# Row maxima spread over 19 steps of a pipelined attention loop, and turned values copied out by ScalarE

## What was changed

Five things change together.

- The maxima of units 18 to 31 are no longer taken in steps 0 to 13 but in steps 0, 1, 3, 4, 6, 7, 9, 10, 12, 13, 15, 16, 17 and 18. The relative scores of the second half (`relative(11)` to `relative(19)`) move from steps 0 to 11 to steps 1 to 14.
- `relative_values(0, ...)` writes to the pair of banks (3, 4) or (5, 6) whose turn it is, and no longer to banks 0 and 1, which the late maxima still use. In step 17 it is split around `natural(30)`.
- The last shift is turned in step 19, and its DMA is issued behind the loads of `x` and of the first mask.
- `keep_values` moves from VectorE to ScalarE for all eight groups.
- Turned values of groups 2 and 3 go to bank 7 (before, bank 2).

```diff
-REL_BEHIND = {0: 11, 1: 12, 3: 13, 4: 14, 5: 15, 7: 16, 8: 17, 9: 18, 11: 19}
+REL_BEHIND = {1: 11, 2: 12, 4: 13, 5: 14, 7: 15, 8: 16, 10: 17, 11: 18, 14: 19}
+MAX_BEHIND = {0: 18, 1: 19, 3: 20, 4: 21, 6: 22, 7: 23, 9: 24, 10: 25, 12: 26, 13: 27, 15: 28, 16: 29, 17: 30, 18: 31}
@@ PAIRS
+    if at in PE_RV:
+        PAIRS.append(("rv", PE_RV.index(at)))
-TURN_BANK = (7, 7, 2, 2, 2, 2, 2, 7)
+TURN_BANK = (7, 7, 7, 7, 2, 2, 2, 7)
 def bank_of(what, n):
-    if what == "rv" and n < 2:
-        return 0
@@ SyncE
-            for half in range(2):
-                place_shift(1, half)
-
+            place_shift(1, 0)
             sp.wait_ge(relv_ready, 2)
             for f in range(2):
                 sp.dma_start(xb[:, 0, 4 * f:4 * f + 4, :], x[f]).then_inc(ld_x_nat, 16)
             sp.dma_start(mask_in[0], mask[0]).then_inc(ld_mask[0], 16)
+            place_shift(1, 1)
@@ TensorE, loop over q
-                if q + AHEAD == UNITS:
+                if q == 19:
                     turn_shift(2 * B - 1)
-                if q in (6, 10):
+                if q in (6, 10, 14, 18):
                     turn_values(q // G - 1)
-                if q + AHEAD < UNITS:
-                    natural(q + AHEAD)
+                if q in MAX_BEHIND and q not in PE_RV:
+                    natural(MAX_BEHIND[q])
-                if q in (14, 18, 22, 26):
+                if q in (22, 26):
                     turn_values(q // G - 1)
-                if q in PE_RV:
-                    relative_values(0, PE_RV.index(q))
+                if q == 16:
+                    relative_values(0, 0)
+                    natural(MAX_BEHIND[q])
+                if q == 17:
+                    relative_values(0, 1, (0, 1))
+                    natural(MAX_BEHIND[q])
+                    relative_values(0, 1, (2, 3))
@@ ScalarE
+            def keep_values(n):
+                act.wait_ge(pv_turned, n + 1)
+                half, b = n // 2 % 2, n % 2 * 2
+                there = pvs[:, n // 4].rearrange("p (b h) c -> p b h c", b=B)
+                run(there[:, b:b + 2, half * HH:(half + 1) * HH, :],
+                    ps[:, TURN_BANK[n], :].rearrange("p (b h c) -> p b h c", b=2, h=HH)[:, :, :, 0:VC],
+                    ACT.Copy).then_inc(pv_kept, 1)
...
-                if (q + AHEAD) % G == 0 and q + AHEAD <= UNITS:
-                    copy_shift((q + AHEAD) // G - 1)
+                if q in MAX_BEHIND and MAX_BEHIND[q] % G == 0:
+                    copy_shift(MAX_BEHIND[q] // G - 1)
+                if q == 19:
+                    copy_shift(2 * B - 1)
...
                 probabilities(q)
+                if q in (5, 9, 13, 17, 22, 26):
+                    keep_values((q + 1) // G - 1 if q < 18 else q // G - 1)
@@ GpSimd
+                if q in (3, 9):
+                    cut_shift(MAX_BEHIND[q] // G - 1)
                 keep_border(q)
-                if q + 3 < UNITS:
+
+                if q == 22:
+                    flatten(q + 2)
+                if q != 21 and q + 3 < UNITS:
                     flatten(q + 3)
+                if q in (15, 19):
+                    cut_shift(6 + (q == 19))
...
-                if q == 19:
+                if q == 20:
                     first_residual(0)
@@ VectorE, loop over q
                 add_relative(q)
-                if q in (6, 10):
-                    keep_values(q // G - 1)
-                if q in (15, 19, 23, 27):
-                    keep_values(q // G - 1)
-                if q + AHEAD < UNITS:
-                    maxima(q + AHEAD)
+                if q in MAX_BEHIND:
+                    maxima(MAX_BEHIND[q])
```

More of the change, by code:

```diff
@@ L105 @@
     [("rel", 10)]]
-REL_BEHIND = {0: 11, 1: 12, 3: 13, 4: 14, 5: 15, 7: 16, 8: 17, 9: 18, 11: 19}
+REL_BEHIND = {1: 11, 2: 12, 4: 13, 5: 14, 7: 15, 8: 16, 10: 17, 11: 18, 14: 19}
+MAX_BEHIND = {0: 18, 1: 19, 3: 20, 4: 21, 6: 22, 7: 23, 9: 24, 10: 25, 12: 26, 13: 27, 15: 28, 16: 29, 17: 30, 18: 31}
+PE_RV = (16, 17)
 PAIRS = [step for steps in STEPS_BEHIND for step in steps if step[0] in ("rel", "fold") or step[1] == 0]
@@ L114 @@
         PAIRS.append(("rel", REL_BEHIND[at]))
+    if at in PE_RV:
+        PAIRS.append(("rv", PE_RV.index(at)))
 PAIRS += [("rv", 3), ("rv", 2)]
-PE_RV = (16, 17)
-TURN_BANK = (7, 7, 2, 2, 2, 2, 2, 7)
+TURN_BANK = (7, 7, 7, 7, 2, 2, 2, 7)
 EARLY_SHIFTS = (AHEAD - 1) // G
 def bank_of(what, n):
-    if what == "rv" and n < 2:
-        return 0
     return 3 + 2 * (PAIRS.index((what, n)) % 2)
@@ L556, in pair_free @@
                     pe.wait_ge(xv_copied, 1)
+                elif kind == "rv":
+                    pe.wait_ge(relv_copied, m + 1)
                 else:
@@ L669, in relative_values @@
                     pass
-                elif f == 1:
+                else:
                     pair_free("rv", 2 * f + half)
[L672 to L675, removed]
                 bank = bank_of("rv", 2 * f + half)
@@ L1111, in _ @@
                     copy_hidden_weights(0, 1)
+            keep_values(6)
             copy_values(2 * B - 1)
             copy_relative_values(1, 1)
+            keep_values(2 * B - 1)
             copy_hidden_weights(1, 0)
@@ L1274, in _ @@
             for q in range(UNITS):
-                if (q + AHEAD) % G == 0 and q + AHEAD <= UNITS:
-                    cut_shift((q + AHEAD) // G - 1)
+                if q in (3, 9):
+                    cut_shift(MAX_BEHIND[q] // G - 1)
                 keep_border(q)
-                if q + 3 < UNITS:
+                if q == 22:
+                    flatten(q + 2)
+                if q != 21 and q + 3 < UNITS:
                     flatten(q + 3)
+                if q in (15, 19):
+                    cut_shift(6 + (q == 19))
                 if q in (11, 12):
@@ L1409, in add_relative @@
                                 ALU.add).then_inc(near_added, 1)
[L1411 to L1417, removed]
             def sum_reciprocal(f):
@@ L1573, in _ @@
                     lower_hidden_weights(0, 0)
-            keep_values(6)
             moments(1, 0, 0)
@@ L1580, in _ @@
             cut_x(0)
-            keep_values(2 * B - 1)
             sum_reciprocal(1)
```

## The program it belongs to

```python
rel_idx = jnp.clip(pos[None, :] - pos[:, None], -32, 32) + 32
scores = jnp.einsum('bihd,bjhd->bhij', Q, K) * inv_sqrt_dk
scores = scores + jnp.einsum('bihd,ijd->bhij', Q, rel_k_emb[rel_idx]) * inv_sqrt_dk
attn = jax.nn.softmax(scores, axis=-1)
ctx = jnp.einsum('bhij,bjhd->bihd', attn, V)
ctx = ctx + jnp.einsum('bhij,ijd->bihd', attn, rel_v_emb[rel_idx])
out = ctx.reshape(B, S, D) @ Wo.T + b_o
```

## Baseline

| what | before |
|---|---|
| time, median of 3 runs (lowest to highest) | 221.12 us (220.9 to 221.28) |
| the profiled execution: its time, its span | 221.7 us, 219.9 us |
| TensorE busy | 191.6 us (87%) |
| VectorE busy | 155.7 us (71%) |
| ScalarE busy | 124.2 us (56%) |
| GpSimd busy | 102.5 us (47%) |
| mean granted TensorE clock | 0.962 |
| `mq` reduction (L1377), busy over 64 | 40.9 us, 680 ns each |

### Profiler output for the unedited kernel

How to read it: one execution, slowest core, us unless ns; L and a number is a source line. 1 busy time by engine, 2 the same in 40 slices (tenths; PEclk the granted TensorE clock), 3 DMA queues, 4 the chain that set the end, 5 groups by cost and what they waited for, 6 DMA issues and landing times.

```text
span 219.9 us, 4818 instructions
## 1 busy us (share of the span) xinstructions
PE 191.6 (87%) x1882; PEld 142.5 (65%) x1882; DVE 155.7 (71%) x351; ACT 124.2 (56%) x198; POOL 102.5 (47%) x156
## 2 busy tenths in 40 slices
PE   7995598999788896799675989999999999999990
PEld 4652367776577774567553657578867878787890
DVE  6798698999999999417969585789564355662024
ACT  4810028728777885645754796596536854654210
POOL 9207451449656879833996816350881030030003
PEclk9997559999999999999999999999999999999997
DMA  5376999563000000004140004110000000010001
GB/s 162 109 199 172 240 285 289 99 185 115 19 3 1 12 3 9 11 14 168 44 173 3 1 15 182 24 72 3 0 0 0 1 3 0 0 48 3 0 0 48
DMA packets 14438, 14.93 MB, mean 68 GB/s; under 512 B 1872, under 2 KB 11344, under 8 KB 14416
## 3 DMA queue, kind: packets, MB, share of 16 engines
q1 hardware_dynamic: 12928, 12.92, 19.7%
q10 hardware_dynamic: 1488, 1.71, 3.2%
HBM read 12.33 MB, written 2.29 MB: 66 GB/s over the span
## 4 chain that ended last, share of the span: by engine, by line
PE 53%; DVE 24%; ACT 7%; DMA 6%; issue 4%; SPq 3%; POOL 1%; ACTq 1%; POOLq 0%; DVEq 0%
PE ps L786 17%; DVE mq L1377 7%; PE ps L689 5%; PE ps L771 5%; PE ps L647 4%; DVE R L1408 4%; PE ps L627 4%; PE ps L606 4%; PE ps L574 2%; DMA k_st<-k_way 2%; DVE ps L1405 2%; DMA k_way<-k_part 2%; ACT R L976 2%; ACT poth L992 2%; PE ps L810 2%
## 5 line engine op out<-in xcount | busy, mean ns | idle before, releaser
L1377 DVE TENSOR_REDUCE mq<-ps 128x2 f32<-128x512 f32 x64 | 40.9, 680 | 3.6 <-PE ps L606 3.6
L786 PE MATMUL ps<-hid,h_upper 128*128 128x512 f32 x128 | 41.0, 401 | 1.1 <-issue 0.5
L606 PE MATMUL ps<-k_st,q_st 128*128 128x256 bf16 x128 | 24.1, 305 | 6.1 <-DMA k_st<-k_way 4.5
L786 PEld LDWEIGHTS ps<-hid,h_upper 128*128 128x128 f32 x128 | 23.4, 188 | 7.3 <-DVE hid L1538 1.0
L627 PE MATMUL ps<-flat,k_st 128*128 128x128 bf16 x256 | 19.6, 219 | 6.8 <-ACT poth L992 6.2
L786 PE MATMUL ps<-hid,h_lower 128*128 128x512 f32 x64 | 25.0, 391 | 0.0
L1234 POOL TENSOR_SCALAR rstd<-mv 128x2 f32<-128x2 f32 x12 | 3.1, 261 | 46.0 <-DVE mv L1481 45.6
L1219 POOL COPY flat<-q_st 128x512 bf16<-128x512 bf16 x32 | 22.0, 690 | 3.2 <-PE ps L539 3.2
L627 PEld LDWEIGHTS ps<-flat,k_st 128*128 128x128 bf16 x256 | 15.1, 97 | 11.7 <-issue 10.2
L992 ACT ACTIVATE poth<-ps 128x512 f32<-128x512 f32 x32 | 18.9, 591 | 6.1 <-DVE ps L1405 6.0
L1408 DVE TENSOR_TENSOR R<-ps,R 128x512 f32<-128x512 f32 x32 | 21.8, 681 | 0.0
(11 more groups left out here) (152 smaller groups left out, 419.0 us busy)
## 6 DMA issues: line engine op xcount, KB each, us to landing
h_whole<-in_h SPq DMA_DIRECT2D x2, 1024.0 KB, 5.3
k_st<-k_way SPq DMA_DIRECT2D x12, 128.0 KB, 4.6
q_way<-q_part SPq DMA_DIRECT2D x4, 192.0 KB, 3.8
k_way<-k_part SPq DMA_DIRECT2D x4, 192.0 KB, 2.8
k_st<-k_way ACTq DMA_DIRECT2D x6, 128.0 KB, 4.4
q_st<-q_way SPq DMA_DIRECT2D x6, 128.0 KB, 4.5
slide<-in_relv SPq DMA_DIRECT2D x1, 768.0 KB, 7.4
xT_sb<-in_xT SPq DMA_DIRECT2D x2, 256.0 KB, 3.1
```

The source lines that it names most:

```text
L606: last = mm(ps[:, n % 2, e * S:(e + 1) * S], positions(f, b, h), keys(b, h), start=True, stop=True)
L786: last = mm(ps[:, BANKS[f][o], :], h_part[layer][m][:, c:c + P], hid[f][:, layer, a, k, :], start=(k == 0 and n == 0), stop=(k == NO - 1 a ...
L1377: v.tensor_reduce(mq[:, at, h:h + 2], ps[:, n % 2, :].rearrange("p (h j) -> p h j", h=2), AX.X, ALU.max).then_inc(nat_read, 1)
```

## Forecast, written ahead of the run

VectorE was taken to bound steps 0 to 13 and be nearly idle in 15 to 18. -6.2 + 1.5 + 2.2 = -2.5, with small frictions -2.2 us: 218.9 us, 216.8 to 221.4 in 8 of 10 cases.

## Measured

Slower: a run takes 4.0% more time than it did.

The changed kernel is slower: 230.15 us in the median of four executions (228.61 to 231.49) against 221.2 us, a ratio of 1.0405 with a 95% interval of 1.032 to 1.049. The prediction was 218.9 us.

What follows compares the result with a forecast made beforehand.

Steps and rivals of the forecast that it cites:

- VectorE set the pace in steps 0 to 13: Steps 0 to 13: VectorE bounds the kernel, two steps' first additions 2.33 us apart without a gap, 1.54 us of it maxima.
- four maxima fewer in front would save about 6 us: Up to step 14: VectorE loses 4 x 1.54 = 6.2 us and two small copies; about 6 us less expected, not more.
- close behind: Up to step 14: TensorE, 8.10 of 10 us busy, is nearly as full as VectorE, so no more than about 6 us saved.
- cost next to nothing: Copies of turned values moved to ScalarE, 6.66 to 7.28 us of 10 busy: almost no added time.
- steps 15 to 17 would give back 1.5 us: TensorE takes three units' natural scores, about 0.7 us each, and a shift's turn; units lose double buffering: 1.5 us lost.
- the last maximum on VectorE would cost 2.2 us in step 18: Step 18: VectorE, 9.73 of 10 us full, takes and negates one maximum before the first attention output's transposes: 2.2 us lost.
- the last shift, late by 4 us, was the strongest way to be slower: Turned in step 19, four GpSimd steps and two DMA trips before unit 24; 4 us late and only 4 saved: 222.5 us.
- nothing changes behind the loop: Behind 133 us: no change in time.

## Review

### Why the prediction was wrong

Step q of the self-attention loop adds the relative terms to the scores of unit q, one of 32 units; the stretches here run from one unit's addition on VectorE to another's. A shift is the negated row maxima of eight units: GpSimd cuts it, and two DMA trips, to DRAM and back, put it into the queries.

The main cause of the slowdown is that the change puts work into and behind steps 14 to 18, where the hand-overs between the engines set the time. Between the additions of units 15 and 25 the changed kernel takes 36.79 us where the kernel before takes 26.81, 9.98 us more. Thinning out the maxima in front of them gives back only 2.40 us. I forecast 218.9 us, and 230.15 was measured. No single wait carries the 9.98 us; the runs name these parts, which overlap and need not add up:

- the last relative scores in step 14 instead of 11: a DMA that places a shift waits for them, and GpSimd waits 4.81 us for that DMA before it can make unit 16's queries. With nothing but these scores moved, to step 12, the kernel took 227.24 us, 2.9 us less (about 2.2 us at like clocks).
- GpSimd's work beside VectorE's additions for the first attention output: two of them take 3.77 us instead of 1.53. With the DMA trips of the last shift left out, moving GpSimd's addition to x three steps later took the kernel from 230.74 to 228.25 us, of which the profiles place 1.05 us between units 0 and 25. In the changed kernel with its trips this move wasn't tried.
- the last unit's maxima and shift: left out, the changed kernel took 225.47 us, 4.7 us less. But the kernel before also gained 3.7 us without them, so the new place isn't shown to be better or worse than the old: the difference of 1 us isn't clear of the noise. The gain hoped for from the move isn't there.
- the copies on ScalarE and the relative values in the units' banks: added to the kernel before, with the maxima left where they were, they made 223.52 us of 221.16, 2.4 us more.

Point by point:

**That VectorE set the pace in steps 0 to 13, and that a unit's maxima took 1.54 of 2.33 us there, was right.** VectorE had no wait there up to unit 14. The pace of a step with maxima stayed at 2.37 us.

**That four maxima fewer in front would save about 6 us was wrong, and it is the first step that failed.** Measured from unit 0's addition to unit 15's, it is 2.40 us. The work did leave VectorE: between these marks it is busy 29.47 us instead of 36.65. But in the steps without maxima it now waits for TensorE, 5.3 us in five waits up to unit 15, against 1.2 in one before. TensorE in turn waits there for ScalarE's exponentials (0.58 us ahead of unit 6, 0.90 ahead of unit 12), which stand in one queue with copies of 1.0 us each. That is only a part of the reason, since these waits come to 2.4 us in all and were 1.6 us in the kernel before; no run isolates the rest. I had summed each engine's busy time, and I had put TensorE "close behind"; I had not followed who waits for whom in a step without maxima. That the copies on ScalarE "cost next to nothing" failed by the same step: their 0.29 us is small, but with the maxima at their old place ScalarE waits 0.7 to 3 us in four places for the turn in front of them. There they cost, together with the banks, 1.87 us up to unit 15, a part of it at the low clock. How the missing 3.8 us divide between these copies and the other hand-overs isn't settled; with the copies put back on VectorE the changed kernel took 231.77 us, no less.

**That steps 15 to 17 would give back 1.5 us was too small, and its mechanism was right in part.** The forecast laid it to the natural scores, a turn and the banks that the relative values hold. From unit 15 to unit 18 it is 2.58 us. TensorE does take the natural scores there, at about 0.7 us each. The banks show no cost there: in the kernel before with only the banks and copies changed, this stretch took 9.99 us against 10.37. What I left out is that the move of the relative scores holds up the DMA for units 16 to 23; with them two steps earlier this stretch is 1.54 us shorter, which leaves 1.04 of the 2.58 us for the terms that I had.

**That the last maximum on VectorE would cost 2.2 us in step 18 came out near, by luck in part.** The distance between the additions of units 18 and 19 grew from 1.94 to 4.36 us, 2.42 more. But with the maximum and the last shift left out it was still 3.02 us, and so it was in the kernel before with only the copies on ScalarE and the banks changed: VectorE then waits 0.99 us for ScalarE's copy before its first transpose. So the maximum is worth 1.34 us of the 2.42.

**What I didn't have at all is the cost of running beside GpSimd.** The late cut of the shift, and the addition to x that now starts behind it, fall on VectorE's additions with two inputs in SBUF. The distance from unit 21's to unit 22's addition grew from 2.24 to 4.49 us. Such an addition takes 0.74 us alone (the changed kernel has one at 157.83 us, with GpSimd idle). It took 1.50 us when it started 0.01 us behind a GpSimd instruction of 0.77 us, as if it had waited for its whole length. VectorE's additions with one input in PSUM, which ran in the same stretch, kept their 0.67 us. The Trainium skill, page "SBUF — State Buffer", section "Who interferes with whom", says that a VectorE instruction with two SBUF inputs contends with a GpSimd instruction that reads SBUF. Of VectorE's 2-port modes the same section of the Trainium skill says that whoever issues first gets the shared ports for its whole instruction. The trace agrees with the first in these two additions, and the 1.50 us fit the second. It isn't so beside every GpSimd instruction: a third such addition, at 113.61, took 0.74 us while GpSimd turned a mask (113.12 us, 1.09 long).

**That the last shift, late by 4 us, was the strongest way to be slower was right in direction and wrong in its object.** I gave that 222.5 us, which my own terms don't add up to: a front that saves 4 us, 1.5 and 2.2 us given back and 4 us of delay make 224.8; 222.5 has the 2.2 us left out. Unit 24's scores did come late (6.2 us, at 115.69 instead of 109.46), but not for the DMA trips: without them the kernel took 230.74 us and TensorE waited the same 3.34 us. GpSimd makes these queries behind a border copy that depends, over ScalarE, on VectorE's blocked additions. In the changed kernel GpSimd waits only 0.34 us more for the DMA behind that, so two chains end within half a microsecond of each other, and cutting one of them showed nothing.

**TensorE's clock was missing from the sum.** After its wait of 3.34 us it ran at the lower of its two levels, a granted clock of 0.50 from 116 to 119 us: eight matmuls of 128 columns took 1.04 instead of 0.61 us. Without the DMA trips the clock stayed at 0.50 from 115 to 125 us, into the matmuls of the attention output, 2.02 us against 1.11, and the stretch from unit 22 to 25 took 12.41 us against 11.14. That the long wait brings the low clock isn't shown. With the last relative scores two steps earlier the clock fell behind a wait of only 1.38 us, and in the profile without unit 31's maxima and the last shift a wait of 2.81 us left it at 1.00. Two of the four timed executions have a mean granted clock of 0.965 and take 228.61 and 228.96 us; the other two have 0.943 and take 231.33 and 231.49. Where those lose their 2.6 us isn't shown, since only the one of 228.96 us was profiled.

**That nothing changes behind the loop was right.** From unit 25's addition to the end both kernels take 103.0 us.

### What to carry to other kernels

An idle stretch of one engine is no free place for its work if the results, or the helpers of that work on other engines, are wanted right behind it. Follow each moved instruction to its last consumer: here the relative scores gated a DMA, the maxima gated a cut on GpSimd, and both gated queries that sit in an in-order queue. And a saving on the engine that sets the pace can stop at the next hand-over before any other engine is full: of 6.2 us of maxima taken from VectorE in front, 2.4 came through. Where two chains end together, remove both before you call either harmless.

### What the runs showed of the hardware

- VectorE's addition of 128x512 with two SBUF inputs, 0.74 us alone, took 1.50 and 2.24 us beside GpSimd instructions that read SBUF, but 0.74 us beside the one that turns a mask. The other way round, GpSimd's cast of 16x256 took 1.12 us instead of 0.76 when such an addition had started first.
- TensorE's granted clock fell to 0.50 around a wait of 3.34 us in the changed kernel, and behind one of 1.38 us when the last relative scores came two steps earlier; with a wait of 2.81 us, without unit 31's maxima and the last shift, it stayed at 1.00. It stayed low for about 3 us in one profile and about 10 in that of the kernel without the last shift's trips. The executions of the changed kernel lie 2.9 us apart, those of the kernel before within 1 us of their median.
